# Three programs of a decoder layer (keys and values, value projection, self-attention) joined into one program per engine

### Which function is being tuned?

```python
x = x + _L0_attn_ref(_layernorm(x), w_q, w_k, w_v, w_o)
x = x + _L0_xattn_ref(_layernorm(x), ctx, ctx, pos, mask, Wq, Wk, Wv, Wo)
x = x + _L0_ffn_ref(_layernorm(x), gate, kernel, bias, lora_A, lora_B, lora_A_shared, lora_B_shared)

def _L0_attn_ref(x, w_q, w_k, w_v, w_o):
    q, k, v = (proj(w_q), proj(w_k), proj(w_v))          # 32 heads of 16
    scores = einsum('bhqd,bhkd->bhqk', q, k) / sqrt(16)
    attn = softmax(scores)
    out = einsum('bhqk,bhkd->bhqd', attn, v)
    return einsum('bse,oe->bso', out, w_o)

def _L0_xattn_ref(query, key, value, position_ids, ...):
    k = key @ Wk                                          # 8 heads of 128
    v = value @ Wv
    k = k * cos[position_ids] + _rotate_half(k) * sin[position_ids]
    ...
```

### Which lines change?

The three programs become one block. `keys_and_values` turns into a class whose parts each engine runs first; its buffers are laid by hand over the memory of the self-attention's, at fixed offsets. In its last block of context, ScalarE and VectorE also finish the norm's statistics, split the value weights of the self-attention (loaded during block 1 into a part of the memory of the raw key weights), and normalise tiles 0 and 1, which TensorE transposes before the last context values. The value projection writes its split tiles straight into the big buffers, without GpSimd's copy and without the second ScalarE copy. The first query, key and output weights are split at tiles 3 to 5, and the first two projections and scores of the self-attention are put between value tiles 8 to 13. All loops of the value projection are unrolled.

```diff
--- before.py
+++ after.py
-def norm_and_values(nc, stack_type, norm1, xt_hi, xt_lo, v1, ident, wv_dram):
-    with stack_type() as stack:
-        m = Memory(nc, stack, "p2_")
...
-            norm1.finish_scalar(nc, act)
...
+class KeysAndValues:
+
+
+    def __init__(self, nc, m, base, banks, x, norm1, ident, drams, wv1_hi, wv1_lo):
+        x_dram, ident_dram, pos_dram, table_dram, ctx_dram, wk_dram, wv_dram, wv1_dram, k_scr, v_scr, cos_scr, sin_scr = drams
+        NKV = KVH * D2
+        NH = NKV // BLOCK
+        KB = 1024
+
+        def sb(name, at, shape, dt=F32):
+            return nc.alloc_sbuf_tensor_at("p1_" + name, shape, dt, offset=base + at)
+
+        raw = {"k": sb("raw_k", 0, [P, KC, NKV]), "v": sb("raw_v", 16 * KB, [P, KC, NKV])}
+        cos_t, sin_t = sb("cos_t", 32 * KB, [P, TOKENS]), sb("sin_t", 40 * KB, [P, TOKENS])
+        rb = [sb("rb0", 48 * KB, [P, BLOCK]), sb("rb1", 144 * KB, [P, BLOCK])]
+        k_out = [sb("k_out0", 50 * KB, [P, BLOCK]), sb("k_out1", 146 * KB, [P, BLOCK])]
+        rows_of = [sb("rows0", 52 * KB, [P, 3 * TPB, 2 * D2]), sb("rows1", 170 * KB, [P, TPB, 2 * D2])]
+        w_hi = {"v": sb("wv_hi", 64 * KB, [P, KC, NKV], F32R), "k": sb("wk_hi", 96 * KB, [P, KC, NKV], F32R)}
+        w_lo = {"v": sb("wv_lo", 80 * KB, [P, KC, NKV], F32R), "k": sb("wk_lo", 112 * KB, [P, KC, NKV], F32R)}
+        c_hi = [sb("c_hi0", 154 * KB, [P, KC, BLOCK], F32R), sb("c_hi1", 128 * KB, [P, KC, BLOCK], F32R)]
+        c_lo = [sb("c_lo0", 162 * KB, [P, KC, BLOCK], F32R), sb("c_lo1", 136 * KB, [P, KC, BLOCK], F32R)]
+        v_out = [sb(f"v_out{i}", (148 + 2 * i) * KB, [P, BLOCK]) for i in range(2)]
+        pos = sb("pos", 152 * KB, [P, TILES], mybir.dt.uint32)
+
+        c_raw = [raw["k"][:, :, 0:BLOCK]] + [raw["v"][:, :, 0:BLOCK]] * (NB - 1)
+        wv1_raw = raw["k"][:, :, BLOCK:NKV]
+        ps_r, ps_k, ps_v = banks
...
+                if b == 1:
+                    need(sp, ready["k"], KVH)
+                    sp.dma_start(wv1_raw, wv1_dram).then_inc(wv1_in, 16)
...
+            def own_value_weights_hi(c):
+                need(act, wv1_in, 16)
+                need(act, v_done, (NB - 1) * KVH)
+                nc.scalar.activation(wv1_hi[:, c, :], wv1_raw[:, c, :], ACT.Copy).then_inc(wv1_part, 1)
...
+            def body(b):
+                for i in range(KVH):
+                    if not (b == NB - 1 and i == KVH - 1):
+                        copy_values(b, i)
+                    if b + 1 < NB and i == 1:
+                        need(act, c_in, (b + 1) * 16)
+                        need(act, k_done, b * KVH)
+                        need(act, v_done, b * KVH)
+                    if b + 1 < NB and i % 2 == 1:
+                        context_hi(b + 1, i // 2)
+                    if b == NB - 1 and 1 <= i <= KC:
+                        own_value_weights_hi(i - 1)
+                    extra(b, i)
+            blocks(first, body)
+            copy_values(NB - 1, KVH - 1)
+
...
+            def own_value_weights_lo(c):
+                need(dve, wv1_part, c + 1)
+                nc.vector.tensor_tensor(wv1_lo[:, c, :], wv1_raw[:, c, :], wv1_hi[:, c, :], ALU.subtract).then_inc(wv1_ready, 1)
...
+            def body(b):
+                for i in range(KVH):
+                    rotate(b, i)
+                    if b + 1 < NB and i % 2 == 1:
+                        context_lo(b + 1, i // 2)
+                    if b < 3:
+                        t = (b - 1) * KVH + i
+                        if t % KVH == 0:
+                            dve.wait_ge(x_in[t // KVH], 16 * KVH)
+                        norm1.collect(nc, t)
+                    if b == NB - 1 and 2 <= i <= KC + 1:
+                        own_value_weights_lo(i - 2)
+                    extra(b, i)
+            blocks(first, body)
+
...
+            def body(b):
+                for i in range(KVH):
+
+                    keys(b, i, (lambda c: need(pe, c_ready, b * KC + c + 1)) if i == 0 else (lambda c: None))
+                    extra(b, i)
+                    values(b, i)
+            blocks(first, body)
+
+        self.sync, self.gpsimd, self.scalar, self.vector, self.tensor = sync, gpsimd, scalar, vector, tensor
+def self_attention(nc, stack_type, x, norm1, norm2, ident, wv_dram, wq_dram, wk_dram, wo_dram, heads_dram, first_drams):
...
         COLS, PCOLS = ROWS * UB * SETS, ROWS * PB * SETS
+        base = nc.sbuf_base
+        xt_hi, xt_lo = m.sb("xt_hi", [P, KC, TOKENS], F32R), m.sb("xt_lo", [P, KC, TOKENS], F32R)
+        v1 = m.sb("v1", [P, TILES, HIDDEN])
...
+        assert nc.sbuf_base == base + 154 * 1024
+        wv_hi, wv_lo = (m.sb(n, [P, KC, HIDDEN], F32R) for n in ("wv_hi", "wv_lo"))
+        xn_at = nc.sbuf_base
+        o_hi, o_lo = m.sb("o_hi", [P, BLOCK], F32R), m.sb("o_lo", [P, BLOCK], F32R)
+        xn = [nc.alloc_sbuf_tensor_at(f"p3_xn{i}", [P, HIDDEN], F32, offset=xn_at + 4 * HIDDEN * i) for i in range(2)]
+        assert xn_at == base + 170 * 1024 and nc.sbuf_base == xn_at + 2 * 4 * HIDDEN
         mx, total, inv = (m.sb(n, [P, COLS]) for n in ("mx", "total", "inv"))
-        o_hi, o_lo = m.sb("o_hi", [P, BLOCK], F32R), m.sb("o_lo", [P, BLOCK], F32R)
+        heads = m.sb("heads", [P, 2 * SETS])
         ps_qk, ps_o = m.ps("ps_qk"), m.ps("ps_o")
         ps_p = [m.ps(f"ps_p{i}") for i in range(2)]
         ps_s = m.ps("ps_s", (P, ROWS, UB * SETS * SEQ))
         ps_y = m.ps("ps_y", (P, 2, HIDDEN))
+        ps_t, ps_v = [ps_y[:, i, :] for i in range(2)], [ps_o, ps_p[0]]
+        xn_ready, transposed, tile_hi, tile_lo = (m.sem(n) for n in ("xn_ready", "transposed", "tile_hi", "tile_lo"))
+        v_done, v_copied = m.sem("v_done"), m.sem("v_copied")
...
+        kv = KeysAndValues(nc, m, base, ([ps_y[:, i, :] for i in range(2)], [ps_s[:, i, :] for i in range(2)], [ps_qk, ps_p[1]]), x, norm1, ident,
+                           first_drams[:7] + (wv_dram,) + first_drams[7:], wv_hi, wv_lo)
         block = stack.enter_context(nc.Block())
...
         @block.sync
         def _(sp):
+            kv.sync(sp)
             sp.dma_start(heads[:, :], heads_dram).then_inc(heads_in, 16)
...
+                need(pe, tile_lo, min((it + 1) * TPB, TILES))
...
-            project("q", 0)
-            project("k", 0)
-            project("q", 1)
-            scores(0)
-            project("k", 1)
-            scores(1)
+            def turn_tile(t):
+                need(pe, xn_ready, t + 1)
+                need(pe, tile_lo, t - 1)
+                for c in range(KC):
+                    tr = nc.tensor.transpose(ps_t[t % 2][:, c * P:(c + 1) * P], xn[t % 2][:, c * P:(c + 1) * P], ident[:, :])
+                tr.then_inc(transposed, 1)
+
+            def values(t):
+                need(pe, tile_lo, t + 1)
+                need(pe, kv.wv1_ready, KC)
+                need(pe, v_copied, t - 1)
+                tile = slice(t * P, (t + 1) * P)
+                product3(nc, ps_v[t % 2][:, :], [(xt_hi[:, c, tile], xt_lo[:, c, tile], wv_hi[:, c, :], wv_lo[:, c, :])
+                                                 for c in range(KC)]).then_inc(v_done, 1)
+
+            def beside_values(b, i):
+                if b == NB - 1 and i == KVH - 1:
+                    turn_tile(0)
+                    turn_tile(1)
+
+            kv.tensor(pe, beside_values)
+            for t in range(TILES):
+                if 0 < t < TILES - 1:
+                    turn_tile(t + 1)
+                values(t)
+                if t == 8:
+                    project("q", 0)
+                if t == 9:
+                    project("k", 0)
+                if t == 10:
+                    project("q", 1)
+                if t == 11:
+                    scores(0)
+                if t == 12:
+                    project("k", 1)
+                if t == 13:
+                    scores(1)
...
+                need(act, transposed, TILES)
                 need(act, y_done, it * TPB)
                 nc.scalar.activation(o_hi[:, :], ps_o[:, :], ACT.Copy).then_inc(out_hi, 1)
 
-            split_hi(act, "q", 0, done["q"], 0)
-            split_hi(act, "k", 0, done["k"], 0)
-            split_hi(act, "o", 0, y_done, 0)
-            act.wait_ge(heads_in, 16)
-            spread_q(0)
-            spread_k(0)
-            spread_q(1)
-            exponentials(0)
-            spread_k(1)
+            def tile_parts_hi(t):
+                need(act, transposed, t + 1)
+                need(act, kv.wv1_ready, KC)
+                nc.scalar.activation(xt_hi[:, :, t * P:(t + 1) * P], ps_t[t % 2].rearrange("p (c n) -> p c n", c=KC), ACT.Copy).then_inc(tile_hi, 1)
+
+            def copy_values(t):
+                need(act, v_done, t + 1)
+                nc.scalar.activation(v1[:, t, :], ps_v[t % 2][:, :], ACT.Copy).then_inc(v_copied, 1)
+
+            def beside_values(b, i):
+                if b == NB - 1 and i == 0:
+                    norm1.finish_scalar(nc, act)
+                if b == NB - 1 and i == KVH - 1:
+                    tile_parts_hi(0)
```

(68 more changed lines are left out.)

437 lines of the change are left out of this document (193 added, 244 removed).

### What did one profiled run look like?

How to read it: one execution, slowest core, us unless ns; L and a number is a source line. 1 busy time by engine, 2 the same in 40 slices (tenths; PEclk the granted TensorE clock), 3 DMA queues, 4 the chain that set the end, 5 groups by cost and what they waited for, 6 DMA issues and landing times.

```text
span 1568.8 us, 25500 instructions
## 1 busy us (share of the span) xinstructions
PE 1470.4 (94%) x10080; PEld 1174.9 (75%) x10080; DVE 1108.2 (71%) x1661; ACT 428.5 (27%) x739; POOL 492.4 (31%) x443
## 2 busy tenths in 40 slices
PE   6999968899998569999999999999999999998998
PEld 5788856677776457887877878777877878876776
DVE  3555433577878677787877788787787887888653
ACT  4111134454544221221222221222222222211321
POOL 4322212233333133332432423433333323322022
PEclk9999989999999779999999999999999999999999
DMA  8454311000000410011120110010020020003011
GB/s 260 132 180 162 103 52 32 10 15 21 8 2 1 141 48 28 28 38 44 32 64 15 41 54 28 28 55 28 28 68 28 15 68 28 28 14 106 1 47 61
DMA packets 79106, 83.90 MB, mean 53 GB/s; under 512 B 9824, under 2 KB 50928, under 8 KB 78736
## 3 DMA queue, kind: packets, MB, share of 16 engines
q1 hardware_dynamic: 68976, 63.42, 12.7%
q10 hardware_dynamic: 9216, 16.78, 3.3%
q0 software_dynamic: 800, 2.11, 0.6%
HBM read 59.22 MB, written 23.07 MB: 52 GB/s over the span
## 4 chain that ended last, share of the span: by engine, by line
PE 61%; DVE 2%; issue 1%; DMA 1%; ACT 0%; POOL 0%; POOLq 0%; SPq 0%; DVEq 0%; ACTq 0%
PE p_ps_q L75 8%; PE p_ps_y L1060 8%; PE p_ps_y L1061 8%; PE p_ps_y L1062 8%; PE p_ps_q L76 7%; PE p_ps_q L77 7%; PE p_ps_s L1022 4%; PE p_ps_o L1047 4%; PE p_ps_p L1032 2%; PE p_ps_y L1642 1%; PE p_ps_y L1643 1%; PE p_ps_y L1644 1%; PE p_ps_o L156 1%; PE p_ps_q L1605 1%; PE p_ps_q L1614 0%
## 5 line engine op out<-in xcount | busy, mean ns | idle before, releaser
L1368 POOL TENSOR_TENSOR p_q_rot<-p_ra,p_rb 128x512 f32<-128x512 f32 x128 | 166.9, 1304 | 286.8 <-DVE p_rb L611 286.8
L1060 PE MATMUL p_ps_y<-p_wo_hi,p_o_hi 128*128 128x512 f32 x512 | 212.4, 415 | 2.5 <-DVE p_o_lo L1255 2.3
L75 PE MATMUL p_ps_q<-p_xt_hi,p_wq_hi 128*128 128x512 f32 x512 | 211.0, 412 | 0.0
L1061 PE MATMUL p_ps_y<-p_wo_lo,p_o_hi 128*128 128x512 f32 x512 | 202.6, 396 | 0.0
L1062 PE MATMUL p_ps_y<-p_wo_hi,p_o_lo 128*128 128x512 f32 x512 | 202.4, 395 | 0.0
L76 PE MATMUL p_ps_q<-p_xt_lo,p_wq_hi 128*128 128x512 f32 x512 | 202.4, 395 | 0.0
L77 PE MATMUL p_ps_q<-p_xt_hi,p_wq_lo 128*128 128x512 f32 x512 | 201.2, 393 | 0.0
L1360 POOL TENSOR_TENSOR p_pn<-p_p,p_inv 128x512 f32<-128x512 f32 x64 | 66.9, 1045 | 301.2 <-DVE p_inv L1235 301.2
L1156 ACT ACTIVATE p_o_hi<-p_ps_o 128x512 fp32r<-128x512 f32 x128 | 69.5, 595 | 281.8 <-PE p_ps_o L1047 279.3
L1265 DVE TENSOR_TENSOR x_sb<-p_ps_y,x_sb 128x512 f32<-128x512 f32 x128 | 88.0, 687 | 78.7 <-PE p_ps_y L1062 78.7
L609 DVE TENSOR_TENSOR p_ra<-p_ps_q,p_cos_t 128x512 f32<-128x512 f32 x128 | 85.9, 671 | 59.7 <-PE p_ps_q L77 56.3
(11 more groups left out here) (206 smaller groups left out, 3046.7 us busy)
## 6 DMA issues: line engine op xcount, KB each, us to landing
p_raw_q<-in_wq SPq DMA_DIRECT2D x36, 256.0 KB, 3.2
v_scratch<-p_v_out SPq DMA_DIRECT2D x32, 256.0 KB, 2.8
k_scratch<-p_k_out SPq DMA_DIRECT2D x32, 256.0 KB, 2.1
p_k_t<-k_scratch ACTq DMA_DIRECT2D x32, 256.0 KB, 2.6
p_v_in<-v_scratch ACTq DMA_DIRECT2D x32, 256.0 KB, 2.8
p_raw_o<-in_wo SPq DMA_DIRECT2D x32, 256.0 KB, 3.8
x_sb<-in_x SPq DMA_DIRECT2D x16, 256.0 KB, 3.0
out<-p_yb SPq DMA_DIRECT2D x16, 256.0 KB, 2.0
```

Of the source, the lines that this page charges most:

```text
L75: nc.tensor.matmul(out, lh, rh, start=(c == 0), stop=False)
L1060: nc.tensor.matmul(ps_y[t][:, :], oh, w_hi["o"][h][:, :], start=(h == 0), stop=False)
L1061: nc.tensor.matmul(ps_y[t][:, :], oh, w_lo["o"][h][:, :], start=False, stop=False)
L1368: nc.gpsimd.tensor_tensor(q_rot[:, h, :], ra[:, :], rb[:, :], ALU.add).then_inc(q_added, 1)
```

### How fast was the old version?

| | before |
|---|---|
| time, median of 3 runs | 1573.37 us (1570.67 to 1573.9) |
| time of the profiled execution | 1570.57 us |
| its span, mean granted clock | 1568.8 us, 0.975 |
| PE / DVE / ACT / POOL busy | 94% / 71% / 27% / 31% |
| mean of a 128x512 matmul (L76) | 395 ns |
| copy of one value tile by ScalarE (L197) | 0.60 us |
| steady value projection: transposes of the first and the last tile in it | 218.34 and 260.15 us, 13 tiles apart, 3.22 us a tile |

### What was predicted before the run?

TensorE was taken to bound this stretch, losing time in handovers between programs. Waits of 17.8 us and low clock of 3.4 make 21 us less, from 1570.6 to 1573.4 down to 1551 us, range 1544 to 1558.

### Did it help?

The edit saved 1.6% of the run time.

The change made the kernel faster: 1546.92 us, median of 4 runs (1546.61 to 1547.52), against 1572.43 us before (1570.67 to 1573.9, 4 runs). The ratio is 0.984, with a 95% interval of 0.9826 to 0.9855: 25.5 us less by the medians. The two profiled executions took 1570.57 and 1547.11 us, spans 1568.8 and 1545.3: 23.5 us less.

A forecast was written before the change was run, and what follows sets the result against it.

The forecast's parts named there:

- The three waits that go: Handovers between programs: TensorE's waits for normalised tile, value weights and query weights vanish, 6.8 + 5.5 + 5.5 = 17.8 us.
- The low clock after a wait: Behind these handovers: about eight and nine matmuls at 0.63 us instead of the mean 0.395, adding 3.4 us.
- the fourth wait: TensorE's 5.2 us for the first normalised probabilities, said to be hidden only in part by threading through value tiles 8 to 13.
- the second scores: After value tile 13: they wait for ScalarE's copy, table load, exponential and key spread, about 4.2 us.
- the forecast 1 to 2: VectorE sums the first probabilities only after shifting the second scores, leaving 1 to 2 us that values 14 and 15 don't cover.
- nothing gained: At the first normalised probabilities: about 5.7 us of new waits stand against 5.2 removed.
- The rival that did not come: Value tile chain on two PSUM banks stalls TensorE 1.5 us in each of 16 tiles: 24 us lost, about 1575; slower 0.03.
- the other rival: Posed for the follow-up runs, without a chance: cheaper value tiles give the gain, handover matters little; boundary put back, under 1548.5 us.

The follow-up runs named there:

- nothing done ahead: Changed kernel in one block, but statistics, root, norm, weight parts and first transposes start only after the last context product; weights still loaded early: 1555.08 us, ratio 0.9895.

### Why was the prediction right?

**The cause.** The kernel got faster because TensorE no longer stands still between three programs: the stretch from the last context product to the first transposed probabilities fell from 92.84 to 67.45 us, 25.39 less. With the step behind it, to the first product of probabilities and values, it fell from 99.64 to 76.00, 23.64 less. Putting the parts back one at a time gives this much of it back:

| put back, one part at a time | the stretch grows by | with the step behind it | the median time by |
|---|---|---|---|
| the block boundary between the context's values and the self-attention's | 5.41 us | 3.62 us | 3.5 us |
| norm, weight parts and first tiles only after the last context product | 9.67 us | 6.79 us | 8.2 us |
| projections and scores behind the last value tile | 1.88 us | 0.89 us | 2.1 us |
| with that, the query weights loaded and split only there | 7.29 us | 6.84 us | 6.6 us |
| sum | 24.25 us of 25.39 | 18.14 us of 23.64 | 20.3 us of 25.5 |

The first two columns differ by what passes behind the last wait, most of it at the low clock. From the first transposes of the probabilities to that product 8.55 us passed in the changed kernel and 5.67 to 7.56 with a part put back, and each put-back is measured against the 8.55. Up to the transposes the parts add up; what the clock takes behind them differs from run to run and no edit isolated it. Of the 25.39 us, 1.1 were not isolated either. The kernel before loaded its value weights only after the boundary, and ScalarE waited 0.96 us for them in its trace, which would account for most of these 1.1; no run put that alone back.

**The three waits that go.** The prediction read four waits of TensorE, 6.8 us for the first normalised tile, 5.5 for the value weights, 5.5 for the query weights and 5.2 for the normalised probabilities, and said that the first three, 17.8 us, would vanish. They did, wholly. The first value product started 0.23 us after the last context product instead of 14.71.

**The low clock after a wait.** The prediction took 3.4 us for the products that ran at the low level behind the two handovers. The twelve products of the first value tile took 218.34 - 214.01 = 4.33 us before and 204.06 - 201.34 = 2.72 after; the first projection took 276.19 - 271.72 = 4.47 before, against 2.73 at the high level. That is 1.61 + 1.74 = 3.35 us, as forecast for these two places. It left out the low clock behind the fourth wait, the one for the normalised probabilities: there 1.75 us more passed in the changed kernel than in the one before, 0.34 of them a wait. Before, the granted clock was 0.50 of full speed from 204 to 214 us, where TensorE mostly waited, and 0.60 in the 4 us after; in the changed kernel it was 1.00 from 199 to 204. Half of full speed is 1.2 GHz, full speed 2.4. The page "TensorE: Matmul & The Clock Gate" of the Trainium skill, section "Wait — 56ns, not 53.3ns?", gives start to start 426.7 ns for 512 columns at 1.2 GHz and 215.7 ns at 2.4. The starts here lie 0.42 to 0.43 us apart at the low level, which agrees, and 2.72 / 12 = 0.227 at the high one, 0.011 more than the page has; the measured value stands.

**Left out: transposes in the gap, and their slow clock.** The first handover cost 14.48 us more than an ordinary step, and the two waits in it make 12.35. The other 2.1 us are eight transposes at the low clock (1.97 us instead of 1.03) and 0.16 at the link before them. As 0.80 us of them moved ahead of the last context product, the prediction was short by 1.3 us here.

**The step that failed: the second scores.** The prediction held that `scores(1)` must wait for the second spread of the keys, behind a value copy, a table load and an exponential on ScalarE, 4.2 us in all, so that the softmax pipeline would gain nothing. That was a misreading: `scores(0)` and `scores(1)` are two units of step 0 and need only the first spreads. In the changed kernel the second ones started right behind value tile 13, before ScalarE even loaded its table:

```profile
258.07 1.16 PE L595 MATMUL p_ps_s<-p_k_x,p_q_x 64*128 64x128 f32 x16
```

```profile
258.79 1.28 ACT L710 ACT_TABLE_LOAD   x1
260.09 1.06 ACT L710 ACTIVATE p_p<-p_s 128x1024 f32<-128x1024 f32 x1
261.05 1.25 ACT L703 ACTIVATE p_k_x<-p_ps_p,p_heads 128x512 f32<-128x512 f32 x2
262.19 0.60 ACT L726 ACTIVATE p_xt_hi<-p_ps_y 128x512 fp32r<-128x512 f32 x1
```

The chain on ScalarE (value copy, table load, exponential, spread) was as long as forecast, but its victim was another: the high part of value tile 15, queued behind it at 262.19 us, which cost TensorE 1.0 us. VectorE's order, the sum of the first probabilities behind the shift of the second scores, left 1.94 us until the transposes started, within the forecast 1 to 2. Together 2.9 us of waits stand where 5.2 were. With projections and scores put back behind the last value tile, the first transposes of the probabilities came 1.88 us later, but the first product of probabilities and values 0.89 us later, because 1.0 us less passed between the two, and the times (1545.31 to 1552.28 us, against 1546.92) settle neither. So the reason for "nothing gained" was wrong, while what the threading is worth in the end lies between nothing and about 2 us and is not settled.

**The sum.** Up to the transposes: 17.8 + 3.35 + 1.3 + 1.9 = 24.35 us; measured, the stretch lost 25.39 - 0.80 = 24.59. The prediction's 17.8 + 3.4 = 21.2 us led to 1551 us, the kernel took 1546.92, inside the range of 1544 to 1558. Between the profiled executions the drop was 23.5 us, 2.3 more than forecast: the transposes' 1.3, the pipeline's 1.9 and 1.67 in later stages whose work is the same, against 1.75 for the low clock behind the fourth wait and 1.0 at the kernel's start, with 0.2 left over. That these nearly cancel is luck. The medians differ by 25.5 us, 2.0 more than the profiled executions, because other parts vary from one execution to the next: TensorE waited 2.0 to 8.7 us for gathered table rows in the seven profiled ones, and what follows the first product of probabilities and values took 1268.2 to 1271.6 us.

**The rival that did not come.** The slower ending that the prediction named needed a stall of 1.5 us in each of 16 tiles. A tile's transposes started every 3.22 us both before and after. The same figure answers the other rival, that the gain came from cheaper tiles (without the second ScalarE copy, GpSimd's copy and the loops): none of these bounded a tile, and the sum above leaves nothing for them.

### What carries over to other kernels?

Where one program ends and the next begins, list what TensorE's first product of the next one needs (loaded, normalised, transposed, split) and do it beside the last products of the one before, on engines that idle there; here that chain was worth 9.7 us and the boundary itself 5.4, up to the first transposed probabilities (6.8 and 3.6 with the step behind them). If a boundary must stay, wait behind it for the last stores: that took 1.8 us off the wait. Let a stretch that is to measure a gain end where the clock is high again in both kernels, since what happens just behind its end can take part of the gain back. When work is threaded into a running pipeline, check for each piece which unit's data it really needs, and look at what stands behind a long chain in the same engine's queue, since that is what will be late.

### What did the runs show of the hardware?

A wait of 1.8 us was once enough to be followed by the low clock, and its price was nearly that of a far longer one. Granted clock in the kernel with the block boundary put back and the stores awaited behind it, where TensorE waited 1.8 us (window, length, busy time and instructions of each engine, clock, DMA share, GB/s):

```profile
201.00:206.00 5.00, 5.00 (x17) 3.92 (x18) 2.13 (x3) 0.46 (x1) 1.85 (x2) 0.66 0.59 164
```

TensorE is busy all the time there and still at 0.66 in the mean: its first products took 0.40 us, and from 201.69 us on they took up to 0.63, for some 3 us. The first value tile's products took 1.70 us longer than at the high level after this wait, 1.69 after the one of 3.65 with the stores awaited ahead of the boundary, and 1.61 after the 14 us of the first handover before. Behind the wait of 4.7 us for the query weights, with those loaded and split late, the first projection took 2.4 us longer (257.12 - 251.97 = 5.15 us against 2.73). In the changed kernel, after the wait of 1.0 us at tile 15, the products from the second on kept 0.39 to 0.40 us and the clock 1.00:

```profile
260.00:268.00 8.00, 5.63 (x24) 3.94 (x22) 4.43 (x5) 3.86 (x7) 0.54 (x1) 1.00 0.00 0
```

Halving the boundary's wait therefore saved its half and, in this pair of runs, nothing of the clock's part.

The length of a wait alone does not decide it. Behind waits of 1.98 and 0.34 us for the normalised probabilities the clock stayed high in the kernel with nothing done ahead, and behind 1.94 and 0.34 us at the same place it fell in the changed kernel. The waits in the first of the two, then its granted clock and, last line, that of the changed kernel:

```profile
278.06 0.66 PE L608 MATMUL p_ps_p<-ident,p_pn 128*128 128x128 f32 x4 [1.98 <-POOL p_pn L889]
279.07 0.66 PE L608 MATMUL p_ps_p<-ident,p_pn 128*128 128x128 f32 x4 [0.34 <-POOL p_pn L889]
...
278.00:284.00 6.00, 5.59 (x56) 4.25 (x60) 3.74 (x4) 2.03 (x3) 3.10 (x5) 1.00 0.00 0
...
268.50:277.00 8.50, 8.10 (x36) 6.25 (x36) 4.58 (x5) 3.09 (x4) 3.83 (x6) 0.60 0.00 0
```

The same products, from the transposes to the first product of probabilities and values, took 5.67 us with nothing done ahead and 8.55 in the changed kernel. What makes the difference no run shows.
